# Broadcasts of the expert weights inside the first steps of the FFN1 loop, through PSUM banks 2 and 3

## The edit

Two broadcasts (numbers 0 and 1, expert 0) stay ahead of the loop. Numbers 2 to 5 are issued in the loop's step 2, 6 to 9 in step 3, 10 to 13 in step 4, 14 and 15 in step 5: on TensorE two between the step's gate and up and its down, two behind its down. All use banks 2 and 3 in turn, and each waits for the copy two numbers earlier. ScalarE copies the step's first one behind the step's silu and its third behind m_ghi; VectorE copies both odd ones ahead of the step's m_g. The wait for all sixteen copies moves from the first down to the fifth (the first that writes bank 2). The first broadcast now waits for both halves of wt1. TensorE's part of `Router` begins with a wait on xlo's first half.

```diff
--- before.py
+++ after.py
@@ -1676,6 +1676,7 @@
 
         @staticmethod
         def tensor(pe):
+            pe.wait_ge(pre_f1.features.lo, pre_f1.features.base + 2)
             pe.wait_ge(s_rwl, 16)
             for t in range(NT):
                 pe.wait_ge(pre_f1.kept, 2 * (t // 4) + 2)
@@ -1691,14 +1692,27 @@
                 for i in range(4):
                     m = pe.transpose(PS[0:96, 1 + hf, P * i:P * i + P], wst1[:, 4 * hf + i, :].bitcast(F32), ident[:])
                 m.then_inc(s_rT, 1)
-            for n in range(2 * E1):
-                e, hf = divmod(n, 2)
-                pe.wait_ge(s_rE, min(n + 1, 2))
-                if n >= 4:
-                    k = (n - 4) // 2 + 1
-                    pe.wait_ge(s_w1a if n % 2 == 0 else s_w1d, k)
-                pe.matmul(PS[:, n % 4, :], sel[:, e, :], wt1[:, HALF * hf:HALF * hf + HALF], start=True, stop=True)\
-                  .then_inc(s_w1m, 1)
+            for n in range(2):
+                Router.spread(pe, n)
+
+        @staticmethod
+        def spread(pe, n):
+            e, hf = divmod(n, 2)
+            pe.wait_ge(s_rE, 2)
+            if n >= 2:
+                pe.wait_ge(s_w1a if n % 2 == 0 else s_w1d, n // 2)
+            pe.matmul(PS[:, 2 + n % 2, :], sel[:, e, :], wt1[:, HALF * hf:HALF * hf + HALF], start=True, stop=True)\
+                .then_inc(s_w1m, 1)
+
+        @staticmethod
+        def keep_a(act, n):
+            act.wait_ge(s_w1m, n + 1)
+            act.activation(wb1[:, n // 2, 0:HALF], PS[:, 2 + n % 2, :], ACT.Copy).then_inc(s_w1a, 1)
+
+        @staticmethod
+        def keep_d(dve, n):
+            dve.wait_ge(s_w1m, n + 1)
+            dve.tensor_copy(wb1[:, n // 2, HALF:T], PS[:, 2 + n % 2, :]).then_inc(s_w1d, 1)
 
         @staticmethod
         def scalar(act):
@@ -1709,9 +1723,7 @@
             for hf in range(2):
                 act.wait_ge(s_rT, hf + 1)
                 act.activation(wt1[:, HALF * hf:HALF * hf + HALF], PS[0:96, 1 + hf, :], ACT.Copy).then_inc(s_rE, 1)
-            for n in range(0, 2 * E1, 2):
-                act.wait_ge(s_w1m, n + 1)
-                act.activation(wb1[:, n // 2, 0:HALF], PS[:, n % 4, :], ACT.Copy).then_inc(s_w1a, 1)
+            Router.keep_a(act, 0)
 
         @staticmethod
         def vector(dve):
@@ -1742,12 +1754,14 @@
             dve.wait_ge(s_f1c, 1)
             stack_weights(dve, st, r_w, wst1)
             assert st.at == RSTEPS, st.at
-            for n in range(1, 2 * E1, 2):
-                dve.wait_ge(s_w1m, n + 1)
-                dve.tensor_copy(wb1[:, n // 2, HALF:T], PS[:, n % 4, :]).then_inc(s_w1d, 1)
+            Router.keep_d(dve, 1)
 
     back1 = tokens_again("f1", y1_t, lambda pe, hf: pe.wait_ge(s_y1, 2 * hf + 2), halves=(1,))
 
+
+    def spread_at(k):
+
+        return [n for n in range(2 + 4 * (k - HEAD), 6 + 4 * (k - HEAD)) if 2 <= n < 2 * E1]
 
     class Ffn1(Stage):
         @staticmethod
@@ -1756,7 +1770,7 @@
                 e, r = divmod(k, 2 * I1)
                 hf, i = divmod(r, I1)
                 hi, lo = w1[e % 2]
-                if k == 0:
+                if k == I1:
                     pe.wait_ge(s_w1a, E1)
                     pe.wait_ge(s_w1d, E1)
                 if r == 0:
@@ -1772,11 +1786,15 @@
             for k in range(NK1 + DLAG):
                 if HEAD <= k < NK1:
                     gate_up(pe, k)
+                for n in spread_at(k)[0:2]:
+                    Router.spread(pe, n)
                 if k == NK1 + DLAG - 1:
                     pe.wait_ge(s_f1s, NK1)
                     back1.half(pe, 0)
                 if k >= DLAG:
                     down(k - DLAG)
+                for n in spread_at(k)[2:4]:
+                    Router.spread(pe, n)
 
         @staticmethod
         def scalar(act):
@@ -1789,6 +1807,8 @@
             for k in range(NK1 + 1):
                 if HEAD <= k < NK1:
                     silu(act, k)
+                for n in spread_at(k)[0:1]:
+                    Router.keep_a(act, n)
                 if k == NK1 - 1:
                     keep_sums(0)
                 if k >= 1:
@@ -1797,6 +1817,8 @@
                     if j >= 3:
                         act.wait_ge(s_f1d, j - 2)
                     act.activation(m_ghi[:, j % 3, :], m_g[:, j % 2, :], ACT.Copy).then_inc(s_f1h, 1)
+                for n in spread_at(k)[2:3]:
+                    Router.keep_a(act, n)
                 e, r = divmod(k, 2 * I1)
                 if e + 1 < E1 and e >= 1 and r in (3, 5, 7):
                     piece = (r - 3) // 2
@@ -1807,6 +1829,8 @@
         @staticmethod
         def vector(dve):
             for k in range(NK1):
+                for n in spread_at(k)[1:4:2]:
+                    Router.keep_d(dve, n)
                 dve.wait_ge(s_u, k + 1)
                 dve.wait_ge(s_f1p, k + 1)
                 if k >= 2:
```

## The computation

```python
probs = softmax(x @ router_w.T)            # 1024 x 8
w = _top_p_weights(probs, 0.9)             # 0 for experts beyond the top 0.9
out = zeros_like(x)
for e in range(8):
    g = silu(x @ gate_w[e].T)              # 1024 x 512
    u = x @ up_w[e].T
    y = g * u @ down_w[e].T                # 1024 x 256
    out = out + y * w[:, e:e + 1]
```

## The kernel as it stood

| | |
|---|---|
| time, median of 3 runs | 938.48 us (936.87 to 939.82) |
| profiled execution | 936.39 us, span 934.6 us |
| mean granted TensorE clock | 0.958 |
| PE / DVE / ACT / POOL busy | 92% / 63% / 50% / 39% |
| share of PE's L554 (`product`) in the chain that ended last | 36% |

### Profiler output for the unedited kernel

How to read it: one execution, slowest core, us unless ns; L and a number is a source line. 1 busy time by engine, 2 the same in 40 slices (tenths; PEclk the granted TensorE clock), 3 DMA queues, 4 the chain that set the end, 5 groups by cost and what they waited for, 6 DMA issues and landing times.

```text
span 934.6 us, 14152 instructions
## 1 busy us (share of the span) xinstructions
PE 858.7 (92%) x5211; PEld 560.1 (60%) x5211; DVE 585.7 (63%) x892; ACT 467.0 (50%) x904; POOL 366.7 (39%) x452
## 2 busy tenths in 40 slices
PE   7868899999898999998989999988999999999994
PEld 5623333333376777776834444357788888888883
DVE  5677889997175777756466777627544444445444
ACT  4116768888746456443125676755424333333423
POOL 3111112440035563524534355512236556555622
PEclk9959999999999999999969999998999999999998
DMA  7785541200001100000692100000110111010001
GB/s 238 165 174 102 105 85 54 70 2 1 2 1 48 45 2 1 1 1 0 183 212 85 55 2 2 3 2 1 68 68 1 68 67 57 12 68 1 1 0 46
DMA packets 22185, 49.04 MB, mean 52 GB/s; under 512 B 5252, under 2 KB 9540, under 8 KB 20836
## 3 DMA queue, kind: packets, MB, share of 16 engines
q0 software_dynamic: 11040, 31.27, 13.4%
q1 hardware_dynamic: 10932, 16.79, 6.9%
q10 hardware_dynamic: 144, 0.07, 0.0%
HBM read 36.58 MB, written 13.63 MB: 54 GB/s over the span
## 4 chain that ended last, share of the span: by engine, by line
PE 52%; DVE 7%; ACT 5%; issue 3%; POOL 1%; ACTq 0%; DVEq 0%; POOLq 0%
PE PS L554 36%; PE PS L843 4%; PE PS L825 4%; PE PS L794 2%; ACT pt L884 2%; DVE stats L332 1%; DVE f_g L1332 1%; PE PS L799 1%; PE PS L293 1%; ACT g_hi L1240 1%; DVE h_lo L1343 1%; PE PS L813 1%; DVE mx L918 1%; PE PS L1146 1%; POOL rstd L346 1%
## 5 line engine op out<-in xcount | busy, mean ns | idle before, releaser
L918 DVE TENSOR_REDUCE mx<-PS 128x2 f32<-128x1024 f32 (+1 forms) x224 | 246.6, 1109 | 53.2 <-PE PS L794 28.5
L884 ACT ACTIVATE pt<-PS 128x512 f32<-128x512 f32 x448 | 222.9, 549 | 91.7 <-PE PS L825 91.6
L1819 DVE TENSOR_TENSOR m_glo<-m_g,m_ghi 128x512 fp32r<-128x512 f32 x64 | 82.5, 1290 | 127.7 <-ACT m_ghi L1799 127.7
L843 PE MATMUL PS<-pt,vaug 128*32 128x256 f32 (+1 forms) x1664 | 141.2, 389 | 1.7 <-ACT o_t L893 0.9
L1835 POOL TENSOR_TENSOR m_sw<-m_s,wb 128x512 f32<-128x512 f32 x64 | 82.7, 1292 | 136.2 <-ACT m_s L1665 112.3
L1665 ACT ACTIVATE m_s<-PS 128x512 f32<-128x512 f32 x64 | 38.3, 598 | 166.5 <-PE PS L554 166.5
L794 PE MATMUL PS<-k_t,q_t 64*128 64x512 f32 (+1 forms) x448 | 98.6, 436 | 21.5 <-DMA q_t<-scr_q 11.5
L825 PE MATMUL PS<-q_t,k_t 64*128 64x512 f32 x448 | 109.5, 484 | 6.7 <-ACT pt L884 6.0
L825 PEld LDWEIGHTS PS<-q_t,k_t 64*128 64x128 f32 x448 | 43.6, 189 | 100.7 <-ACT pt L884 85.3
L554 PE MATMUL PS<-xhi,w_hi 128*128 128x512 f32 x256 | 101.0, 395 | 0.0
L554 PE MATMUL PS<-xlo,w_hi 128*128 128x512 f32 x256 | 100.6, 393 | 0.0
(11 more groups left out here) (240 smaller groups left out, 1487.2 us busy)
## 6 DMA issues: line engine op xcount, KB each, us to landing
stage<-in_w_f POOLq DMA_DIRECT2D x7, 1536.0 KB, 7.1
k_t<-scr_k POOLq DMA_DIRECT2D x6, 512.0 KB, 5.8
stage<-in_w_f POOLq DMA_DIRECT2D x6, 512.0 KB, 3.8
k_t<-scr_k POOLq DMA_DIRECT2D x8, 256.0 KB, 5.2
scr_k<-parts SPq DMA_DIRECT2D x8, 256.0 KB, 3.4
q_t<-scr_q POOLq DMA_DIRECT2D x8, 256.0 KB, 7.4
q_t<-scr_q POOLq DMA_DIRECT2D x4, 512.0 KB, 6.5
q_t<-scr_q POOLq DMA_DIRECT2D x2, 1024.0 KB, 10.9
```

The lines of the kernel that those rows point to most:

```text
L843: m = pe.matmul(PS[32 * j:32 * j + 32, 7, lo - 256 * half:256], vaug[:, kt, w:w + 32], pt[:, s % 4, par, lo:hi], start=kt == 0, stop=s + 1 ...
L884: act.activation(pt[:, s % 4, par, q0:HALF], PS[:, 4 + (2 * s + par) % 3, q0:HALF], ACT.Exp, scale=0.25).then_inc(s_e, 1)
L918: dve.tensor_reduce(mx[:, u % 4, qt:qt + 5:4, kh], PS[:, 2 * (n % 2):2 * (n % 2) + 2, 0:w], AX.X, ALU.max).then_inc(s_max, 1)
L1819: dve.tensor_tensor(m_glo[:, k % 3, :], m_g[:, k % 2, :], m_ghi[:, k % 3, :].bitcast(F32), ALU.subtract)\
```

## Measured

Change in run time: +0.28%.

| | before | after |
|---|---|---|
| median, 20 runs each | 939.86 us (935.83 to 946.12) | 942.23 us (939.58 to 945.55) |
| profiled execution / its span | 936.39 / 934.6 us | 939.58 / 937.8 us |
| mean granted TensorE clock | 0.958 | 0.955 |

The ratio is 1.0028, 95% interval 1.0015 to 1.0041: the change costs 2.6 us, between 1.4 and 3.9 us, or 0.28%. In the two profiled executions the spans differ by 3.2 us.

A forecast was written before the change was run, and what follows sets the result against it. The prediction took TensorE as the bound from the loop's first product, matmuls about 0.24 us apart. Its terms, +0.5 +1.4 +3.6 -2.0 = +3.5 us, taken as +3.4, gave 941.9 us, range 939.6 to 944.0.

The forecast's parts named there:

- TensorE bounds the stretch: From the loop's first product onward TensorE sets the time, matmuls about 0.24 us apart, and every other engine follows.
- Three waits of 1.2 us: Steps 2, 3 and 4: the fourth broadcast waits for VectorE's copy of the second, 1.2 us each, 3.6 us in all.
- The first up product waits 1.4 us for m_g: Step 2: the second product needs the first m_g, behind copy and m_sw, so TensorE waits about 1.4 us.
- The first broadcast starts 0.5 us late: Ahead of the loop: the first broadcast now waits for both halves of the transposed weights, 0.5 us.
- The waits taken away ahead of the loop: Sixteen broadcasts hold TensorE 5.5 us, back to back 3.8 us; gain 1.7 us at most, about 2 us with small gaps.
- Sum: Whole change: +0.5 +1.4 +3.6 -2.0 = +3.5 us, of which +3.4 was taken.
- Nothing is given back: Behind step 5 TensorE is full again, as before, so none of the added time is recovered.
- The strongest way to the other side: VectorE's and ScalarE's queues run further ahead, the three waits vanish; time 938.4 us; no separate chance given.

## Looking back

### Why the prediction was right

The change moved fourteen of the sixteen broadcasts of the expert weights from ahead of the loop into its steps 2 to 5, through two PSUM banks. The forecast was 941.9 us, from 939.6 to 944.0, slower by 3.4 us. Measured were 942.23 us against 939.86 us, ratio 1.0028 (1.0015 to 1.0041), some 2.6 us; in the traces the stretch from the last matmul of step 1 to the first of step 6 grew by 3.19 us, from 23.75 to 26.94 us. That the forecast time is off by 0.3 us only is partly luck: it was reckoned from 938.48 us, the median of three runs, while twenty runs gave 939.86 us, 1.4 us more, and the medians lie 2.4 us apart, 1.0 us less than forecast. The chances leaned too far: 0.62 was put on slower and 0.34 on within 0.3%, and the ratio of 1.0028 lies just inside 0.3%, with an interval that reaches to both sides of it.

**The main cause: an order in two in-order queues makes TensorE wait for the fourth broadcast of steps 2, 3 and 4.** The fourth broadcast writes the bank of the second, which VectorE's copy frees. On VectorE that copy stands behind m_glo of the step before (the low part of m_g); m_glo waits for m_ghi (the high part), which on ScalarE stands behind the copy of the step's own first broadcast. With only VectorE's copy moved ahead of m_glo the stretch fell by 2.97 us, to 23.97 us, and the ratio to the kernel before is 1.0002 (0.9989 to 1.0014). With only ScalarE's m_ghi moved ahead of its copy it fell by 2.24 us. The rival, that two banks are too few for four broadcasts a step, fell with it: in the run with VectorE's copy moved all fourteen broadcasts in the loop went through the same two banks without a wait.

The prediction's terms one by one:

- TensorE bounds the stretch, and each wait there is paid in full. Right: each wait that was taken away shortened the stretch, and nothing made up for it later; TensorE is busy for all 216 us from 684 to 900 us in both kernels, and the time behind the stretch is 254.2 us in both.
- Three waits of 1.2 us, 3.6 us in all. The mechanism was right, the size a little too large: 2.97 us, 0.99 us each. The forecast spoke of the step's m_glo; it is the one that belongs to the step before. The chain came to 3.0 us (from the start of the step's first broadcast at 669.59 to that of the fourth at 672.62) and not 3.3 us, because the sum added whole lengths where the starts of one queue lie closer: m_ghi starts at 670.53, 0.50 us behind the start of ScalarE's copy, which is 0.60 us long, and VectorE's copy starts at 671.79, 0.61 us behind m_glo, which is 0.69 us long.
- The first up product waits 1.4 us for m_g, whose bank it writes, because the copy, m_sw and m_g of step 0 follow one another behind the first broadcast. Right: 1.62 us from start to start where 0.23 us is the pace, 1.39 us. With the gate product of step 3 put into that wait, the stretch fell by 1.33 us.
- The first broadcast starts 0.5 us late. Right: 658.66 against 658.19; it writes a bank that a transpose used. Paid in full it is not quite: with the banks swapped, beside the other two edits, 0.40 us came back, of which 0.24 us ahead of the first gate product and 0.14 us at the up product behind it.
- The waits taken away ahead of the loop are worth 2 us. Too high: with both orders changed and the banks swapped the stretch was 22.24 us, 1.51 us under the kernel before. The sum priced all sixteen broadcasts at the pace of 0.24 us, 3.8 us. In that kernel seven pairs take 0.48 to 0.49 us each, but the first takes 0.81 us, since its second broadcast waits for the other half of wt1; in all 4.2 us.
- Sum: 0.40 + 1.33 + 2.97 - 1.51 = 3.19 us. That it meets the difference of the two traces proves nothing, as the 0.40 us is what the other two edits left over; what stands on runs of their own is 1.33 and 2.97 us. The prediction had 3.5 us; its two errors, 0.6 us too much loss in the three waits and 0.5 us too much gain, cancelled for the most part, and that is luck.
- "Nothing is given back": right. Behind the stretch both kernels take 254.2 us.

The strongest way to the other side, that VectorE and ScalarE run further ahead and the waits vanish, didn't occur by itself. Its outcome, the time of the kernel before to 0.1 us, is what came once VectorE's order was changed: 938.72 us against 938.7 us for the kernel before, timed beside it.

On the queues, the Trainium skill says in "Perfetto Trace Analysis", section "Tensor Engine Instruction (MATMUL, LD_WEIGHTS)", that ScalarE, VectorE and GpSimd are strict FIFO. The trace agrees: in step 3 VectorE stood idle until 671.18 us, with m_glo at the head of its queue and behind it a copy whose matmul was done at 670.23 us.

### What to carry to other kernels

Work put between the steps of a pipelined loop to fill an engine brings its own dependencies into the queues of the engines that serve it. Before placing it, follow the wait of each new instruction through every in-order queue: a copy that frees a buffer belongs ahead of an instruction whose own wait, through another queue, ends only behind work of the same step. And price the gain first: here 5.5 us of broadcasts held only 1.5 us of recoverable time. The late first broadcast and the late first product used that up (0.40 and 1.33 us), and three closed chains of 1 us each were the loss. One copy moved in VectorE's order brought the kernel back to the time of the one before; only with all three edits was it faster, 0.9981 (0.9967 to 0.9994).

### What the runs showed of the hardware

- VectorE's m_glo, a subtraction with both operands in SBUF, takes 0.69 us alone and 1.36 us when GpSimd's m_sw runs beside it, while in the kernel before its eight copies from PSUM take 0.68 to 0.69 us each, although two m_sw run beside the first of them (659.40, 2.52 us). The order with m_ghi first moved m_glo under m_sw in steps 3 and 4, and that goes with 0.17 us of the 0.73 us by which it gave back less than the other order. By the Trainium skill, "SBUF — State Buffer", section "Who interferes with whom", a VectorE instruction with two SBUF inputs contends with a GpSimd instruction that reads SBUF; the trace agrees, with these two lengths.
- A matmul that has waited costs more than its wait: the next one follows 0.31 to 0.34 us behind it and not 0.23 us, seen at each of the four waits of TensorE in the loop of the changed kernel, and even where the wait was 0.04 us. What causes it wasn't tested.
- The place where the loop starts isn't fixed from program to program: 655.73 to 659.34 us in the six profiled executions, with the granted clock ahead of it between 0.50 and 0.66 in the window from 648 to 656 us. The two that started latest have the gate product of step 3 ahead of the up product of step 2, and differ from the changed kernel only behind that point. The cause wasn't tested; it is why the stretch and not the span was compared.
